# Three moves inside one slot: a VectorE normalise between two sums of squares, a ScalarE square between two gates, a TensorE mean between the values

## Chip, cores and metric

The kernel runs on one core of one Trainium2 chip. The metric is the device time of one execution in microseconds (us). The time before is the median of three runs.

## What is computed

The reference is an adaptive-layernorm block. A first attention on 8 sequences of 256 tokens and 128 channels is followed by six layers of local attention (16 heads of 64, windows of 32, each looking at itself and the window before) and a gated feed-forward. Cut to the six layers, which take nearly all of the time:

```
def attn_layer(x, Wqkv, qs, ksc, Wo):
    q, k, v = split(x @ Wqkv, 3)                    # 16 heads of 64
    q = l2norm(q) * qs ; k = l2norm(k) * ksc
    q = q * cos * scale + rotate_half(q) * sin * scale
    k = k * cos / scale + rotate_half(k) * sin / scale
    return local_attention(q, k, v) @ Wo            # softmax over 64 keys, mask

def ffn_layer(x, g, bln, W1, b1, W2, b2):
    xn = (x - mean(x)) / sqrt(var(x) + 1e-05) * g + bln
    a, gate = split(xn @ W1 + b1, 2)                # 341 hidden each
    return a * gelu(gate) @ W2 + b2

for i in range(6):
    x = attn_layer(shift_tokens(x), ...) + x
    x = ffn_layer(shift_tokens(x), ...) + x
```

## The kernel before

The work of the six layers is cut into 48 slots, one for each sequence in each layer, numbered `g`. Slot `g` is a software pipeline: it holds the queries, keys and scores of sequence-layer `g`, the projections of `g + 1`, the output of the attention of `g - 1`, the layer norm of the feed-forward of `g - 2`, and the products with W1 and W2 of `g - 3` (`LAG` is 3). A sequence has 256 tokens in two halves, `m = 0` and `m = 1`. A helper's index `(pair, m, g)` names the slot, the half and the group of eight heads.

Every engine has its own program, in an order written out by hand in a function `slot`, and inside the middle slots it runs in a hardware loop. The engines are tied together by semaphores alone, each counted up by the work that it is named after. All results of TensorE lie in eight PSUM banks that are used again several times in a slot, so that many waits say "the bank has been read".

TensorE (PE), second part of its slot: the v projection `v(g, 1)` (L822, L825, L826, into banks 0 and 1), the nine products of `values` (L1003 to L1005, three for each tile of the 341 hidden values; tile 2 goes to bank 2, tiles 0 and 1 to bank 3), the two products of `mean_of_parts` (L997, L998, bank 6), `attend(g - 1, 1, 0)` (L956, banks 0 and 1, so it waits for `v_copied`), three turns (L705) of q, k and p, `attend(g - 1, 1, 1)` (L956), the masks (L895), the scores (L907), the turn of the attention's output `turn_o(g - 1, 1)` (L705, waits for `o_normed`), the projections q and k of the next slot, `variance` (L992, bank 2), most of `project_out` (L981), and the projection `v(g + 1, 0)` (L822, bank 2 and 3), which waits for `f_log`, since the logarithm reads the variance from bank 2.

ScalarE (ACT): exponentials (L1310), the table load for gelu, the gates 0 and 1 (L1373, from bank 7), the square of q for its norm, `square_of(g + 1, 0, 0)` (L1269), gate 2 (L1373, 85 rows of bank 6), the copy of v (`copy_v`, L1302), two pieces of the next x (L1261, L1262), a further square, and the copies of the turned q, k and p (L1287, L1296, L1317). Later come `square_of(g + 1, 1, 0)` (L1269) and the logarithm of the variance (L1352, `f_log`).

VectorE (DVE): `rope_products` (L1680, L1684), each pair followed by a square on ACT; the product of the feed-forward's tile 2 (L1748), `subtract_mean` (L1740), the products of tiles 0 and 1 (L1748), `normalise(g - 1, 1, 0)` (L1721, L1724), two sums of squares (L1693), the guard (L1700), `normalise(g - 1, 1, 1)` (L1721, L1724), two `centre` (L1708, L1712), and the next `rope_products` (L1680, L1684), `add` (L1754) and `residual` (L1732).

GpSimd (POOL) adds the halves of the rotation (L468), scales by the inverse norms (L477), divides by the deviation (L504, L510) and, in two slots of each layer, also splits the next layer's weights (L492). ACT's `round_norm` (L1359) waits for L510.

Of the kernel before, what the change touches and what calls it, by code (L numbers as in the profile page):

```python
# [26 lines left out]
B, N, E = 8, 256, 128  # L27
# [21 lines left out]
LAG = 3  # L49
# [4 lines left out]
CREDIT = 8  # L54
# [18 lines left out]
def build(nc, xT, w1s, w2s, w3T, woT, cT, wmod, wqkv, scales, wo, params, w1, w2, consts, out):  # L73
    with ExitStack() as ctx:
# [17 lines left out]
        gate = sb("gate", [P, 2, B])  # L92
# [120 lines left out]
        ps = ctx.enter_context(nc.psum_tensor("ps", [P, 8, 512], F32))  # L213
# [40 lines left out]
        s = {n: sem(n) for n in names}  # L254
# [388 lines left out]
        def _(pe):  # L643
# [350 lines left out]
            def mean_of_parts(parted, f, bank, done):  # L994

                pe.wait_ge(s[parted], CREDIT + f + 1)
                pe.matmul(ps[:, bank, 0:N], mean_r[:, :], f_nl[:, :], start=True, stop=False)  # L997
                pe.matmul(ps[:, bank, 0:N], mean_r[:, :], f_nh[:, :], start=False, stop=True).then_inc(s[done], 1)  # L998

            def up(out, k, i):  # L1000

                w = slice(P * i, P * i + P)
                pe.matmul(out, w1_lo[:, k, w], f_hi[:, :], start=True, stop=False, skip_group_check=True)  # L1003
                pe.matmul(out, w1_hi[:, k, w], f_lo[:, :], start=False, stop=False, skip_group_check=True)  # L1004
                return pe.matmul(out, w1_hi[:, k, w], f_hi[:, :], start=False, stop=True, skip_group_check=True)  # L1005
# [12 lines left out]
            def gate_2(f):  # L1018
                up(ps[:, 6, 0:N], 1, 2).then_inc(s["f_gate_up"], 1)

            def values(f, ahead=True):

                if ahead:
                    q_read(2 * f + 8)
                else:
                    pe.wait_ge(s["p_copied"], CREDIT + 2 * f + 6)
                up(ps[:, 2, 0:N], 0, 2).then_inc(s["f_value_up"], 1)
                up(ps[:, 3, 0:N], 0, 0)
                up(ps[:, 3, N:2 * N], 0, 1).then_inc(s["f_value_up"], 1)

# [40 lines left out]
            def slot(g, att=True, norm=True, ff=True, ahead=True):  # L1071
                turn_q(g, 0)
                if att:
                    attend(g - 1, 0, 0)
                turn_k(g, 0)
                if att:
                    attend(g - 1, 0, 1)
                    turn_p(g - 1, 1)
                masks_before(g, att)
                scores(0, 0)  # L1080
                scores(0, 1)
                if att:
                    turn_o(g - 1, 0)
                if ahead:
                    q(g + 1, 0)
                if ff:
                    gates_01(g - LAG)
                if ahead:
                    k(g + 1, 0)
                if ff:  # L1090
                    gate_2(g - LAG)
                v(g, 1)
                if ff:
                    values(g - LAG, ahead)
                if norm:
                    pe.wait_ge(s["f_gated"], CREDIT + 3 * (g - LAG) + 3)
                    mean_of_parts("f_x_parted", g - 2, 6, "f_mean")

                if att:
                    attend(g - 1, 1, 0)  # L1100
                turn_q(g, 1, ff)
                turn_k(g, 1, ff)
                turn_p(g, 0)
                if att:
                    attend(g - 1, 1, 1)
                masks_after(g)
                scores(1, 0)
                scores(1, 1)
                if att:
                    turn_o(g - 1, 1)  # L1110
                if ahead:
                    if not att:
                        pe.wait_ge(s["v_copied"], CREDIT + 2 * g + 2)
                    q(g + 1, 1)
                    k(g + 1, 1)
                    if norm:
                        pe.wait_ge(s["centred"], CREDIT + 4 * g + 4)
                        variance(g - 2, 2)
                    if att:
                        project_out(g - 1, end=7)  # L1120
                    if norm:
                        pe.wait_ge(s["f_log"], CREDIT + g - 1)
                    v(g + 1, 0)
                    if ff:
                        q_read(2 * g + 3)
                        down_parted(g - LAG)
                    if att:
                        project_out(g - 1, first=7)
# [13 lines left out]
            g = SLOTS - 1  # L1142
# [39 lines left out]
        def _(act):  # L1182
# [204 lines left out]
            def to_exps(g, att=True, shifted=True, norm=True, ff=True, ahead=True, after=None, layer=None):  # L1387
# [15 lines left out]
                if ff:  # L1403
                    act.preload_act_table_set("gelu_and_others")
                    gate(g - LAG, 0, ps[:, 7, 0:N], 1)
                    gate(g - LAG, 1, ps[:, 7, N:2 * N], 1)
                if ahead:
                    square_of(g + 1, 0, 0)
                if ff:
                    gate(g - LAG, 2, ps[:, 6, 0:N], 2)  # L1410
                copy_v(g, 1)
                if ahead:
                    high(g + 1, 1)
# [88 lines left out]
            g = SLOTS - 1  # L1502
# [21 lines left out]
        def _(dve):  # L1524
# [232 lines left out]
            def slot(g, att=True, norm=True, ff=True, ahead=True):  # L1757
# [19 lines left out]
                    normalise(g - 1, 1, 0)  # L1777
                if ahead:
                    sum_squares(g + 1, 0, 0)
                    sum_squares(g + 1, 0, 1)  # L1780
                    guard(g + 1, 0)
                if att:
                    normalise(g - 1, 1, 1)

                centre(g, 1, 0)
                centre(g, 1, 1)
# [33 lines left out]
            g = SLOTS - 1  # L1820
# [119 lines left out]
```

## Time and profile before

| | |
|---|---|
| median of 3 runs | 1622.84 us (1622.05 to 1630.04) |
| profiled execution, its own time | 1630.08 us |
| its span, first to last instruction | 1628.3 us |
| PE busy | 1536.7 us, 94% |
| weight loads busy | 1267.4 us, 78% |
| DVE busy | 1302.9 us, 80% |
| ACT busy | 1289.3 us, 79% |
| POOL busy | 1235.0 us, 76% |
| mean granted TensorE clock | 0.977 |

The profile gives for each engine how long it was busy, and its idle times with the work that ended each. All four engines are busy for three quarters of the span or more, so each holds the others up at some place in a slot. The ends of matmuls are modelled, and a weight load overlaps the matmul before it. The slots are 29.0 to 29.3 us long, and up to 30.0 where POOL splits weights.

### The profile page before, as it was taken

The page shows a single profiled execution, that of the slowest core. Times are in us where ns is not written, and L with a number is a line of the kernel's source. Part 1 is how long each engine was busy: PE and PEld are TensorE (multiplying, and loading weights), DVE is VectorE, ACT ScalarE, POOL GpSimd, SP SyncE. Part 2 cuts the span into 40 slices and gives each one's busy share as a digit, 9 for nine tenths or more (in the row PEclk, how much of TensorE's full clock was granted, in tenths as well). Part 3 has the DMA queues.
Part 4 walks back from the last instruction along what each step waited for, and adds up shares of the span by engine and source line. Part 5 has one row for each costly group of instructions (what it writes and reads, how often), then busy time and mean ns, then how long its engine had stood idle before and what let it go on. Part 6 is the DMA issues. An engine that isn't in the chain of part 4 may idle for free.

```text
span 1628.3 us, 89556 instructions
## 1 busy us (share of the span) xinstructions
PE 1536.7 (94%) x36698; PEld 1267.4 (78%) x36698; DVE 1302.9 (80%) x1945; ACT 1289.3 (79%) x2058; POOL 1235.0 (76%) x954
## 2 busy tenths in 40 slices
PE   7898689999999999999999999999999999999986
PEld 3575578888888888888888888888888888888865
DVE  5475758888888888888888888888888888888853
ACT  5596657889788888887888888888788897888863
POOL 2201847889988889889889888889888899888841
PEclk9798789999999999999999999999999999999999
DMA  3000224322334223324233243322342223322221
GB/s 133 1 0 1 50 52 114 72 66 62 73 94 112 67 64 75 94 58 116 70 75 72 76 112 77 75 71 54 94 118 72 67 62 72 94 70 67 65 68 37
DMA packets 75874, 116.88 MB, mean 72 GB/s; under 512 B 17311, under 2 KB 27293, under 8 KB 74909
## 3 DMA queue, kind: packets, MB, share of 16 engines
q1 hardware_dynamic: 75804, 116.12, 28.5%
q8 instruction: 24, 0.39, 0.1%
q14 instruction: 46, 0.37, 0.1%
HBM read 19.17 MB, written 1.05 MB: 12 GB/s over the span
## 4 chain that ended last, share of the span: by engine, by line
PE 72%; DVE 11%; issue 8%; POOL 5%; ACT 2%; DVEq 1%; DMA 0%; POOLq 0%; ACTq 0%; SPq 0%
PE ps L705 11%; PE ps L981 9%; PE ps L822 8%; PE ps L825 7%; PE ps L826 7%; DVE norm L1693 6%; PE ps L907 5%; PE ps L956 5%; PE ps L1003 3%; PE ps L694 2%; POOL arena L477 2%; PE ps L1005 2%; PE ps L1004 2%; DVE arena L1724 2%; POOL arena L468 1%
## 5 line engine op out<-in xcount | busy, mean ns | idle before, releaser
L468 POOL TENSOR_TENSOR arena<-arena 128x1024 f32<-128x1024 f32 x192 | 457.7, 2384 | 38.7 <-DVE arena L1684 25.2
L477 POOL TENSOR_TENSOR arena<-arena,rnorm 128x1024 f32<-128x1024 f32 x192 | 361.9, 1907 | 80.6 <-ACT rnorm L1280 80.2
L705 PE MATMUL ps<-cst,arena 64*128 64x64 f32 x6656 | 289.8, 229 | 35.3 <-DVE arena L1724 7.9
L705 PEld LDWEIGHTS ps<-cst,arena 64*128 64x128 f32 x6656 | 247.8, 140 | 95.0 <-issue 83.8
L1269 ACT ACTIVATE arena<-ps 128x1024 f32<-128x1024 f32 x192 | 197.1, 1027 | 106.5 <-DVE arena L1684 104.9
L1680 DVE TENSOR_TENSOR arena<-ps,rope 128x1024 f32<-128x1024 f32 x192 | 234.1, 1219 | 27.4 <-PE ps L826 26.3
L1684 DVE TENSOR_TENSOR arena<-ps,rope 128x1024 f32<-128x1024 f32 x192 | 232.9, 1213 | 0.0
L825 PE MATMUL ps<-wqkv_lo,x_hi 128*128 128x512 f32 x576 | 230.0, 399 | 0.0
L826 PE MATMUL ps<-wqkv_hi,x_hi 128*128 128x512 f32 x576 | 229.6, 399 | 0.0
L1693 DVE TENSOR_REDUCE norm<-arena 128x16 f32<-128x1024 f32 x192 | 228.2, 1208 | 0.2 <-ACT arena L1269 0.2
L822 PE MATMUL ps<-wqkv_hi,x_lo 128*128 128x512 f32 x576 | 201.5, 431 | 0.6 <-issue 0.6
L981 PE MATMUL ps<-arena,wo_sb 128*128 128x256 f32 x768 | 183.1, 381 | 2.4 <-ACT arena L1325 2.4
L956 PE MATMUL ps<-v_sb,arena 64*32 64x66 f32 x12288 | 167.0, 227 | 4.2 <-issue 3.8
L907 PE MATMUL ps<-k_t,arena 64*32 64x64 f32 x12288 | 163.9, 227 | 6.8 <-issue 6.8
L907 PEld LDWEIGHTS ps<-k_t,arena 64*32 64x32 f32 x12288 | 142.3, 106 | 28.9 <-issue 18.0
L981 PEld LDWEIGHTS ps<-arena,wo_sb 128*128 128x128 f32 x768 | 143.1, 191 | 20.7 <-ACT arena L1325 2.8
L956 PEld LDWEIGHTS ps<-v_sb,arena 64*32 64x32 f32 x12288 | 135.8, 106 | 21.5 <-issue 4.7
L1724 DVE TENSOR_TENSOR arena<-ps,rden 128x512 f32<-128x512 f32 x192 | 132.7, 691 | 14.4
L1708 DVE TENSOR_REDUCE rmax<-ps 128x8 f32<-128x512 f32 x192 | 130.7, 681 | 14.1 <-PE ps L907 13.9
L1712 DVE TENSOR_TENSOR arena<-ps,rmax 128x512 f32<-128x512 f32 x192 | 132.7, 691 | 10.5
L825 PEld LDWEIGHTS ps<-wqkv_lo,x_hi 128*128 128x128 f32 x576 | 109.7, 190 | 26.8
L826 PEld LDWEIGHTS ps<-wqkv_hi,x_hi 128*128 128x128 f32 x576 | 109.5, 190 | 26.3
(164 smaller groups left out, 2952.3 us busy)
## 6 DMA issues: line engine op xcount, KB each, us to landing
v_sb<-v_nat SPq DMA_DIRECT2D x576, 130.0 KB
v_sb<-v_nat SPq DMA_DIRECT2D x192, 65.0 KB
wqkv_sb<-wqkv SPq DMA_DIRECT2D x6, 1536.0 KB, 6.5
v_sb<-v_sb SPq DMA_DIRECT2D x96, 65.0 KB
wo_sb<-wo SPq DMA_DIRECT2D x6, 512.0 KB, 3.9
w_sb<-w SPq DMA_DIRECT2D x6, 341.0 KB
x<-xT SPq DMA_DIRECT2D x1, 1024.0 KB, 5.1
scl<-scales SPq DMA_DIRECT2D x6, 128.0 KB, 6.2
```

The source lines that it names most:

```text
L468: pool.tensor_tensor(t_cos[:, m, j, :], t_cos[:, m, j, :], t_sin[:, j, :], ALU.add)\
L477: pool.tensor_tensor(x, x, rnorm[:, H * j:H * j + H].unsqueeze(2).to_broadcast([P, H, D]), ALU.mult).then_inc(s[done], 1)
L705: mm = pe.transpose(ps[0:width, bank + t, 64 * c:64 * c + 64], src[r], ident[r, r], tile_position=(64 * t, 0))
L822: pe.matmul(ps[:, bank + c, :], x_lo[:, m, :], wqkv_hi[:, w], start=True, stop=False)
L825: pe.matmul(ps[:, bank + c, :], x_hi[:, m, :], wqkv_lo[:, w], start=False, stop=False)
L826: mm = pe.matmul(ps[:, bank + c, :], x_hi[:, m, :], wqkv_hi[:, w], start=False, stop=True)
L907: mm = pe.matmul(ps[W * w:W * w + W, bank + c, SPAN * hh:SPAN * hh + SPAN], q_t[r, 4 * g + hh, W * w:W * w + W], k_t[r, 4 * g + hh, P * m ...
L956: mm = pe.matmul(ps[W * w:W * w + W, bank + c, ON * hh:ON * hh + ON], p_t[r, h, W * w:W * w + W], v_sb[r, m, w, VD * h:VD * h + ON], start ...
L981: mm = pe.matmul(ps[:, bank, 0:N], wo_sb[:, c, :], o_t[:, c, :], start=(c == 0), stop=(c == H // 2 - 1), skip_group_check=True)
L1680: dve.tensor_tensor(t_cos[:, m, j, :].rearrange("p (h d) -> p h d", h=H), src.rearrange("p a (h d) -> p (a h) d", h=8), tc.unsqueeze(1).to ...
L1684: dve.tensor_tensor(t_sin[:, j, :].rearrange("p (h s d) -> p h s d", h=H, s=2), src.rearrange("p a (h s d) -> p (a h) s d", h=8, s=2)[:, : ...
L1693: dve.tensor_reduce(norm2[:, H * j:H * j + H, 0], sq[:, j, :].rearrange("p (h d) -> p h d", h=H), AX.X, ALU.add).then_inc(s["normed"], 1)
```

## The change

Three things move, and one wait is counted lower. On PE `values` is cut in two: the product of tile 2 stays where it was, then come the two products of the mean, then those of tiles 0 and 1. The mean waits for two gates of the slot and not for three; gate 2 is now the second. On ACT gate 1 goes from before the square to behind gate 2, so that the square stands between gates 0 and 2. On DVE `normalise(g - 1, 1, 1)` goes from behind the two sums of squares and the guard to between the two sums.

```
@@ -1018,13 +1018,15 @@
-            def values(f, ahead=True):
+            def value_2(f, ahead=True):
 
                 if ahead:
                     q_read(2 * f + 8)
                 else:
                     pe.wait_ge(s["p_copied"], CREDIT + 2 * f + 6)
                 up(ps[:, 2, 0:N], 0, 2).then_inc(s["f_value_up"], 1)
+
+            def values_01(f):
                 up(ps[:, 3, 0:N], 0, 0)
                 up(ps[:, 3, N:2 * N], 0, 1).then_inc(s["f_value_up"], 1)
 
@@ -1091,10 +1093,12 @@
                     gate_2(g - LAG)
                 v(g, 1)
                 if ff:
-                    values(g - LAG, ahead)
+                    value_2(g - LAG, ahead)
                 if norm:
-                    pe.wait_ge(s["f_gated"], CREDIT + 3 * (g - LAG) + 3)
+                    pe.wait_ge(s["f_gated"], CREDIT + 3 * (g - LAG) + 2)
                     mean_of_parts("f_x_parted", g - 2, 6, "f_mean")
+                if ff:
+                    values_01(g - LAG)
 
                 if att:
                     attend(g - 1, 1, 0)
@@ -1403,11 +1407,11 @@
                 if ff:
                     act.preload_act_table_set("gelu_and_others")
                     gate(g - LAG, 0, ps[:, 7, 0:N], 1)
-                    gate(g - LAG, 1, ps[:, 7, N:2 * N], 1)
                 if ahead:
                     square_of(g + 1, 0, 0)
                 if ff:
                     gate(g - LAG, 2, ps[:, 6, 0:N], 2)
+                    gate(g - LAG, 1, ps[:, 7, N:2 * N], 1)
                 copy_v(g, 1)
@@ -1777,10 +1781,11 @@
                     normalise(g - 1, 1, 0)
                 if ahead:
                     sum_squares(g + 1, 0, 0)
+                if att:
+                    normalise(g - 1, 1, 1)
+                if ahead:
                     sum_squares(g + 1, 0, 1)
                     guard(g + 1, 0)
-                if att:
-                    normalise(g - 1, 1, 1)
 
                 centre(g, 1, 0)
```

On PE, in the loop's body, from the last value products to the third attend, the program before reads:

```order
L1003 MATMUL ps<-f_hi,w_lo 128x256
L1004 MATMUL ps<-f_lo,w_hi 128x256
L1005 MATMUL ps<-f_hi,w_hi 128x256
L1096 ISA
L997 MATMUL ps<-f_nl,mean_r 128x256 [waits f_x_parted,f_gated]
L998 MATMUL ps<-f_nh,mean_r 128x256
L935 ISA
L936 REGISTER_ALU [waits v_moved]
L941 REGISTER_ALU [waits p_copied]
L956 MATMUL ps<-v_sb,arena 32x66 [waits v_copied]
L956 MATMUL ps<-v_sb,arena 32x66 x31
L705 MATMUL ps<-cst,arena 128x64 [waits f_centred,q_scaled,f_gated]
```

and the changed one:

```order
L1005 MATMUL ps<-f_hi,w_hi 128x256
L1098 ISA
L997 MATMUL ps<-f_nl,mean_r 128x256 [waits f_x_parted,f_gated]
L998 MATMUL ps<-f_nh,mean_r 128x256
L1003 MATMUL ps<-f_hi,w_lo 128x256
...
L1005 MATMUL ps<-f_hi,w_hi 128x256
...
L956 MATMUL ps<-v_sb,arena 32x66 [waits v_copied]
L956 MATMUL ps<-v_sb,arena 32x66 x31
L860 REGISTER_ALU [waits q_scaled]
L705 MATMUL ps<-cst,arena 128x64 [waits f_gated,f_centred]
```

The two rows of the mean stand six matmuls earlier, and a register operation (L860) stands ahead of the turn behind the attend, for which the listing before needed none.

On ACT, in the loop's body, from the first gate to the copy of v (L1302 before, L1306 now), the program before reads:

```order
L1373 ACTIVATE f_g<-ps,par 128x256 [waits f_gate_up]
L1373 ACTIVATE f_g<-ps,par 128x256 [waits f_gate_up,f_parted,p_h_loaded]
L1267 ISA
L1268 ISA [waits roped]
L1269 ACTIVATE arena<-ps 128x1024 [waits normed]
L1372 REGISTER_ALU [waits f_parted,p_h_loaded]
L1373 ACTIVATE f_g<-ps,par 85x256 [waits f_gate_up]
L1301 ISA [waits v_proj]
L1302 ACTIVATE v_nat<-ps 128x8x2x64 [waits v_moved]
```

and the changed one (its lines are numbered 4 higher, so that L1373 is L1377 and L1269 is L1273):

```order
L1377 ACTIVATE f_g<-ps,par 128x256 [waits f_gate_up]
L1271 ISA
L1272 ISA [waits roped]
L1273 ACTIVATE arena<-ps 128x1024 [waits normed]
L1376 REGISTER_ALU [waits f_parted,p_h_loaded]
L1377 ACTIVATE f_g<-ps,par 85x256 [waits f_gate_up]
L1377 ACTIVATE f_g<-ps,par 128x256 [waits f_gate_up,f_parted,p_h_loaded]
L1305 ISA [waits v_proj]
L1306 ACTIVATE v_nat<-ps 128x8x2x64 [waits v_moved]
```

The full-size gate that stood ahead of the square is now the last instruction ahead of the copy of v.

On DVE, in the loop's body, from the multiply of `normalise(g - 1, 1, 0)` to the first maximum of `centre`, the program before reads:

```order
L1724 TENSOR_TENSOR arena<-ps,rden 128x2x4x64 [waits o_turned]
L1691 REGISTER_ALU
L1692 REGISTER_ALU [waits squared]
L1693 TENSOR_REDUCE norm<-arena 128x16 [waits guarded]
L1691 REGISTER_ALU
L1693 TENSOR_REDUCE norm<-arena 128x16 [waits guarded,squared]
L1700 TENSOR_REDUCE normg<-norm 128x32 [waits logged,normed]
L1717 REGISTER_ALU
L1721 RECIPROCAL rden<-ps 128x8 [waits attended]
L1724 TENSOR_TENSOR arena<-ps,rden 128x2x4x64 [waits o_turned,recip]
L1705 REGISTER_ALU
L1708 TENSOR_REDUCE rmax<-ps 128x2x4 [waits scored]
```

and the changed one (L1721 is L1725 here, L1693 is L1697, L1708 is L1712):

```order
L1728 TENSOR_TENSOR arena<-ps,rden 128x2x4x64 [waits o_turned]
L1695 REGISTER_ALU
L1696 REGISTER_ALU [waits squared]
L1697 TENSOR_REDUCE norm<-arena 128x16 [waits guarded]
L1721 REGISTER_ALU
L1725 RECIPROCAL rden<-ps 128x8 [waits attended]
L1728 TENSOR_TENSOR arena<-ps,rden 128x2x4x64 [waits o_turned,recip]
L1695 REGISTER_ALU
L1697 TENSOR_REDUCE norm<-arena 128x16 [waits guarded,squared]
L1704 TENSOR_REDUCE normg<-norm 128x32 [waits logged,normed]
L1709 REGISTER_ALU
L1712 TENSOR_REDUCE rmax<-ps 128x2x4 [waits scored]
```

The reciprocal, which waits for `attended`, stands between the two reductions, and the second reduction and the guard stand between it and the centring.

## Rows read from the trace of the kernel before

**Rows 1.** List of waits, whole span: us in total, times, longest us.

```profile
PEld ps L1003 <- ACT arena L1269: 16.2, 44, 0.4
...
PE ps L705 <- DVE arena L1724: 7.9, 38, 0.5
```

**Rows 2.** Timeline of ACT, slot A: start us, us, what, count.

```profile
807.71 0.84 ACT L1373 ACTIVATE f_g<-ps,par 128x256 f32<-128x256 f32 x2
808.44 1.03 ACT L1269 ACTIVATE arena<-ps 128x1024 f32<-128x1024 f32 x1
809.35 0.47 ACT L1373 ACTIVATE f_g<-ps,par 85x256 f32<-85x256 f32 x1
809.70 1.05 ACT L1302 ACTIVATE v_nat<-ps 128x1024 f32<-128x1024 f32 x1
```

**Rows 3.** Timeline of DVE, slot A: start, us, what [idle before <- releaser].

```profile
806.92 1.22 DVE L1684 TENSOR_TENSOR arena<-ps,rope 128x1024 f32<-128x1024 f32 x1
...
811.29 0.42 DVE L1740 TENSOR_TENSOR f_a<-f_a,ps 128x256 f32<-128x256 f32 x1 [0.50 <-PE ps L998]
...
813.34 2.33 DVE L1693 TENSOR_REDUCE norm<-arena 128x16 f32<-128x1024 f32 x2
815.71 0.22 DVE L1700 TENSOR_REDUCE normg<-norm 128x32 f32<-128x64 f32 x1
815.84 0.20 DVE L1721 RECIPROCAL rden<-ps 128x8 f32<-128x8 f32 x1
816.08 0.69 DVE L1724 TENSOR_TENSOR arena<-ps,rden 128x512 f32<-128x512 f32 x1
816.68 0.68 DVE L1708 TENSOR_REDUCE rmax<-ps 128x8 f32<-128x512 f32 x1
...
819.38 1.23 DVE L1680 TENSOR_TENSOR arena<-ps,rope 128x1024 f32<-128x1024 f32 x1
...
829.61 1.21 DVE L1693 TENSOR_REDUCE norm<-arena 128x16 f32<-128x1024 f32 x1
```

**Rows 4.** Timeline of PE, slot A.

```profile
811.02 0.86 PE L956 MATMUL ps<-v_sb,arena 64*32 64x66 f32 x64
...
813.81 0.86 PE L956 MATMUL ps<-v_sb,arena 64*32 64x66 f32 x64
...
816.91 0.72 PE L705 MATMUL ps<-cst,arena 64*128 64x64 f32 x16 [0.19 <-DVE arena L1724]
```

**Rows 5.** Timeline of ACT, end of slot A.

```profile
821.86 1.02 ACT L1269 ACTIVATE arena<-ps 128x1024 f32<-128x1024 f32 x1 [1.74 <-DVE arena L1684]
822.78 0.38 ACT L1352 ACTIVATE f_a<-ps 128x256 f32<-128x256 f32 x1
```

**Rows 6.** Timeline of the weight loads, end of slot A.

```profile
823.70 0.41 PEld L822 LDWEIGHTS ps<-wqkv_hi,x_lo 128*128 128x128 f32 x2
```

**Rows 7.** Timelines of DVE, ACT and PE, slot B.

```profile
895.30 1.22 DVE L1684 TENSOR_TENSOR arena<-ps,rope 128x1024 f32<-128x1024 f32 x1
...
896.63 1.03 ACT L1269 ACTIVATE arena<-ps 128x1024 f32<-128x1024 f32 x1
...
899.22 0.86 PE L956 MATMUL ps<-v_sb,arena 64*32 64x66 f32 x64
```

**Rows 8.** Timelines of PE and DVE, an early slot.

```profile
255.79 0.87 PE L956 MATMUL ps<-v_sb,arena 64*32 64x66 f32 x64
...
256.69 0.21 DVE L1721 RECIPROCAL rden<-ps 128x8 f32<-128x8 f32 x1 [0.37 <-PE ps L956]
```

**Rows 9.** Timeline of ACT where its layer loop jumps back.

```profile
760.53 1.14 ACT L1310 ACTIVATE arena<-arena 128x512 f32<-128x512 f32 x2
763.94 1.02 ACT L1269 ACTIVATE arena<-ps 128x1024 f32<-128x1024 f32 x1 [2.27 <-DVE arena L1684]
```

**Rows 10.** Timeline of ACT after the slots with split weights.

```profile
887.01 0.42 ACT L1359 ACTIVATE f_hi<-f_a 128x256 fp32r<-128x256 f32 x1 [1.43 <-POOL f_a L510]
```

More of the change, by code:

```diff
@@ L1019, in gate_2, with value_2 @@
                 up(ps[:, 6, 0:N], 1, 2).then_inc(s["f_gate_up"], 1)
-            def values(f, ahead=True):
+            def value_2(f, ahead=True):
                 if ahead:
@@ L1027, in values, with values_01 @@
                 up(ps[:, 2, 0:N], 0, 2).then_inc(s["f_value_up"], 1)
+            def values_01(f):
                 up(ps[:, 3, 0:N], 0, 0)
@@ L1093, in slot @@
                 if ff:
-                    values(g - LAG, ahead)
+                    value_2(g - LAG, ahead)
                 if norm:
-                    pe.wait_ge(s["f_gated"], CREDIT + 3 * (g - LAG) + 3)
+                    pe.wait_ge(s["f_gated"], CREDIT + 3 * (g - LAG) + 2)
                     mean_of_parts("f_x_parted", g - 2, 6, "f_mean")
+                if ff:
+                    values_01(g - LAG)
                 if att:
@@ L1405, in to_exps @@
                     gate(g - LAG, 0, ps[:, 7, 0:N], 1)
-                    gate(g - LAG, 1, ps[:, 7, N:2 * N], 1)
                 if ahead:
@@ L1410, in to_exps @@
                     gate(g - LAG, 2, ps[:, 6, 0:N], 2)
+                    gate(g - LAG, 1, ps[:, 7, N:2 * N], 1)
                 copy_v(g, 1)
@@ L1779, in slot @@
                     sum_squares(g + 1, 0, 0)
+                if att:
+                    normalise(g - 1, 1, 1)
+                if ahead:
                     sum_squares(g + 1, 0, 1)
                     guard(g + 1, 0)
-                if att:
-                    normalise(g - 1, 1, 1)
                 centre(g, 1, 0)
```

## The prediction

> **What bounds the kernel now.** I read the list of waits first, then the timelines of PE, VectorE (DVE), ScalarE (ACT) and GpSimd through single slots, then the chain that ended last through the same stretches. The loop runs 48 slots; 44 of them have every stage. They repeat to a few hundredths of a microsecond, so one slot, read closely, gives the whole. All clock times below are from the slot at 801 to 831 us ("slot A") unless I say otherwise.
>
> PE is nearly full, and the list of waits shows the two small holes that this change is near: the weight load of the value products behind the ACT square, 16.2 us over 44 slots, 0.37 each, and the last turn of o behind DVE's normalise, 7.9 over 38, 0.21 each [rows 1]. The chain runs through PE to the mean, then through DVE: DVE waits 0.50 for the mean [rows 3], then works without a pause to the normalise that ends at 816.08 + 0.69 = 816.77, and PE starts the turn at 816.91 [rows 3, 4]. From this I take 0.14 as the price of a handover on which PE really waits.
>
> Three times of PE carry the sum. S is the start of the third attend (L956, 811.02), A that of the fourth (813.81), V the load of the next v projection (L822, 823.70) [rows 4, 6]. So A is S + 2.79 and V is S + 12.68. V comes behind the wait for f_log: the logarithm (L1352) ends at 822.78 + 0.38 = 823.16 [rows 5], and has 0.54 to spare.
>
> There are two kinds of slot. In A the square (L1269) could start when DVE's rope product ends, 806.92 + 1.22 = 808.14 [rows 3], but the two gates hold ACT until 808.44 [rows 2]. In slot B (885 to 915 us) the rope product ends at 895.30 + 1.22 = 896.52 and the square starts at 896.63: DVE is what it waits for, with a handover of 0.11 [rows 7]. Read slot by slot in the same way, 18 of the 44 are like A and 26 like B.
>
> **ACT.** One gate moves behind the square. It took 0.84 - 0.47 = 0.37 of ACT's queue [rows 2]. In A the square starts at 808.14 + 0.11 = 808.25, 0.19 sooner; in B nothing is gained. But copy_v (L1302) stands behind gate 1 now, and PE's third attend waits for copy_v, which frees its banks. From the square's start to copy_v's start was 809.70 - 808.44 = 1.26 [rows 2]; with the gate it is 1.63, copy_v takes 1.05, the handover 0.14: S comes 2.82 after the start of the square. In A that is 811.07, 0.05 later than now. In B it is 896.63 + 2.82 = 899.45, against 899.22 [rows 7], 0.23 later. The handover has not been seen at this place. Its lower bound is nothing, its upper 0.37, the mean hole in front of the value products [rows 1]; I take the 0.14 of the turn, also a wait for an elementwise result at the head of a packed group.
>
> Behind copy_v on ACT stand the next x_hi, a square and the copies of q and k. They slip by at most 0.37, and only where ACT had no pause of its own does that reach anyone.
>
> **PE.** The mean moves ahead of six of the value matmuls. It still needs gate 2, which read its bank: square start + (809.35 - 808.44) + 0.47 + 0.14 = 1.52 after the square's start [rows 2]. PE now goes from the square's end to the third attend in 811.02 - 809.47 = 1.55, so it is at that attend 2.58 after the square's start [rows 2, 4], or 2.68 with a 0.10 wait for gate 2. Both are below 2.82: this wait lies inside the one for copy_v and costs nothing; without that cover it is 0.10 a slot. The order listing shows one more register operation before the following turn. A register operation has no time of its own in the trace: between nothing and the 0.14 of a whole handover, and I take nothing.
>
> **DVE.** The mean arrives some 0.7 sooner, so the 0.50 wait goes [rows 3]. That is worth nothing by itself, because DVE now meets a wait it did not have. Normalise (1,1) moves ahead of one reduction and the guard, and it needs the fourth attend. In an early slot, where DVE really waited, it started 256.69 - 255.79 = 0.90 after the attend's first matmul [rows 8]. So it starts at A + 0.90, 814.71 or a little later, where today it starts at 815.84 with DVE full until then [rows 3]. The new normalise is early enough to take away PE's hole at the turn of o, at most 0.21. The price is behind it: reduction and guard are now after the wait and not before.
>
> From A, in DVE's own rows [rows 3]: 0.90 to the reciprocal, 0.24 to the multiply, 0.60 to the next operation, 1.25 for one reduction (1.21 and 0.04 to the guard), 0.13 to the centring: A + 3.12. Today it is 816.68 - 813.81 = A + 2.87. Then 2.70 to the rope product, 819.38 to 821.86 = 2.48 to ACT's square, 822.78 + 0.38 - 821.86 = 1.30 to the end of the logarithm, 0.14 to PE: V can be at A + 9.74, that is S + 12.53 [rows 3, 5]. Today V is S + 12.68. So f_log becomes the limit, and of the hole that closes at the turn only 0.15 arrives at V.
>
> **The sum.** An A slot: 811.07 + 12.53 = 823.60 against 823.70, 0.10 less, 18 of them, -1.8 us. A plain B slot: 899.45 + 12.53 = 911.98 against 899.22 + 12.68 = 911.90, 0.08 more; 26 less 5 less 10 (below) is 11 of them, +0.9 us.
>
> Five slots end ACT's inner part with the jump back of its layer loop: the exponentials end at 760.53 + 1.14 = 761.67 and the next square only starts at 763.94, after a pause of 2.27, the longest of its kind [rows 9]. What is late at the centring goes through to f_log there. The centring is late by 0.23 + 0.25 = 0.48; I take 0.40, as a little slack is left: +2.0 us.
>
> Five pairs of slots hold GpSimd's weight splits, and GpSimd then sets the time: ACT waits 1.43 for it in round_norm at 887.01 [rows 10]. Its train starts from the reciprocal deviation behind f_log. The logarithm ended 12.14 after S (823.16 - 811.02); it will end at S + 2.79 + 9.60 = S + 12.39 with an S that is 0.23 later, so 0.48 late: +2.4 us. The start and the drain change by a few tenths and I count nothing.
>
> Together -1.8 + 0.9 + 2.0 + 2.4 = +3.5 us. The profiled execution took 1630.08 us with a span of 1628.3, so it would be 1633.6; the median of the runs is 1622.84, 7 us lower, with one run at 1630.04 as long as the profiled one. I carry the difference over to the median: 1626.3, rounded to 1626.5. About 0.5%, 8 us, is what a measurement of this kernel can tell from no change.
>
> **A rule weighed.** The Trainium skill, page "Perfetto Trace Analysis", section "Optimization Strategy", says to find the gaps on the most contended engine and to let what blocks them start sooner. The change does that to both holes of PE, and by the rule alone it would be faster by the size of the holes. The trace names the same holes, but also what stands 0.54 us behind one of them, so I keep the rule as the case for the second rival.
>
> **The rivals.** First, slower (chance 0.28). Everything late on DVE reaches PE: the 0.48 of the centring, in all 44 slots, is 21 us, 1644. The place is the wait for the centring in front of the second k projection, and for f_log in front of v; the mechanism is that DVE stands idle for the fourth attend. It decides from 0.10 a slot more than I count (8 - 3.5 us over 44 slots). For it speaks that the new chain from A to V has no slack at all, and that the handover behind copy_v may be 0.37; against it that the rope product starts 2.70 after the centring only because DVE is in order, and PE's own work from the turn to V is long.
>
> Second, faster (chance 0.14): the holes close and stay closed. Both are 16.2 + 7.9 = 24 us [rows 1], which would be 1599; with the 0.14 to 0.21 at the turn alone, 6 to 9 us, 1614 to 1617. It needs copy_v not to hold the third attend, so a handover of nearly nothing, and f_log to be on time. Against it: by rows f_log is the limit even where S does not move, and then an average slot gains 0.15, 6.6 us.
>
> Third, the forecast, no measurable change (chance 0.58), 1619 to 1630 by itself. That the change does not do what it says can be left out: the order listing shows all three moves in the loop's body.
>
> **How the numbers follow.** The handover at copy_v between 0 and 0.37 moves the sum by -6 to +10 us; the extra register operation adds 0 to 6. That gives 1620 to 1640 around the sum; towards the faster rival I reach to 1614, towards the slower to 1641, and leave out its last part and the 1599. Faster 0.14, same 0.58, slower 0.28.
>
> **What would show it.** In the changed profile: the 16.2 us of the value load fall only in the A slots (to about 0.2 each there); the wait of DVE for the mean is gone; a new DVE wait for L956 of some 0.6 appears in 44 slots; PE no longer waits for DVE's multiply at the turn; PE's weight load of v waits for the logarithm in nearly every slot; attend starts 2.8 after the square starts. I am wrong if the third attend starts less than 2.7 after the square, if f_log still has 0.3 to spare, or if PE waits for the centring before k.

## The result and the profile after

| | before | changed |
|---|---|---|
| median, range (10 runs each, same chip) | 1625.05 us (1622.05 to 1630.51) | 1615.92 us (1614.08 to 1623.23) |
| profiled span | 1628.3 us | 1614.0 us |
| first to last mean product (L998), 47 of them | 1351.8 us | 1341.2 us |

The ratio is 0.9939, with a 95% interval of 0.9922 to 0.9957: the changed kernel is 0.6% faster. The forecast was no measurable change. The span also holds a start that differs by up to 8 us between profiles of any two kernels here (the first mean product stands at 214.7 to 222.7 us), so the stretch in the table's last row says more than the span.

The page of the changed kernel, first the span and the busy time of each engine, then the granted clock in tenths over 40 slices:

```profile
span 1614.0 us, 89556 instructions
PE 1508.1 (93%) x36698; PEld 1247.9 (77%) x36698; DVE 1305.1 (81%) x1945; ACT 1285.5 (80%) x2058; POOL 1233.4 (76%) x954
...
PEclk9899799999999999999999999999999999999989
```

The number of instructions is as before, and the mean granted clock is 0.980 where it was 0.977. PE was busy for 1536.7 us before and is now for 1508.1: no matmul went away, so part of what was booked as busy was waiting.

The list of waits, against [rows 1] (engine and line, what it waited for, us in total, times, longest; L1269 is now L1273, L1721 is L1725):

```profile
DVE rden L1725 <- PE ps L956: 33.8, 58, 4.8
...
PEld ps L1003 <- ACT arena L1273: 13.1, 44, 0.4
...
PE ps L956 <- ACT v_nat L1306: 6.7, 42, 0.2
...
PE ps L822 <- ACT f_a L1356: 2.5, 4, 0.6
```

The row of the last turn behind L1724 in [rows 1] is gone, and DVE's wait for the mean too. DVE waits for the fourth attend instead, PE waits for the copy of v in 42 slots, and in 4 places PE waits for the logarithm. The value load waits 3.1 us less, which would be 0.17 in each of the prediction's 18 A slots.

One slot of the changed kernel, ACT first (start, duration, what), against [rows 2]:

```profile
798.52 1.03 ACT L1273 ACTIVATE arena<-ps 128x1024 f32<-128x1024 f32 x1
799.44 0.82 ACT L1377 ACTIVATE f_g<-ps,par 85x256 f32<-85x256 f32 x2
800.15 1.03 ACT L1306 ACTIVATE v_nat<-ps 128x1024 f32<-128x1024 f32 x1
...
803.89 1.02 ACT L1300 ACTIVATE k_t<-ps 128x1024 f32<-128x1024 f32 x1
...
812.91 0.38 ACT L1356 ACTIVATE f_a<-ps 128x256 f32<-128x256 f32 x1
```

PE in the same slot, against [rows 4], with the weight load of [rows 6] in a fence of its own:

```profile
801.33 0.86 PE L956 MATMUL ps<-v_sb,arena 64*32 64x66 f32 x64 [0.15 <-ACT v_nat L1306]
802.12 1.70 PE L705 MATMUL ps<-cst,arena 64*128 64x64 f32 x48
803.75 0.87 PE L956 MATMUL ps<-v_sb,arena 64*32 64x66 f32 x64
805.00 0.29 PE L895 MATMUL ps<-mask_bf,place_bf 32*128 32x256 bf16 x4 [0.39 <-issue]
...
806.68 0.71 PE L705 MATMUL ps<-cst,arena 64*128 64x64 f32 x16
```

```profile
813.46 0.41 PEld L822 LDWEIGHTS ps<-wqkv_hi,x_lo 128*128 128x128 f32 x2
```

DVE in the same slot, against [rows 3]:

```profile
800.98 0.41 DVE L1744 TENSOR_TENSOR f_a<-f_a,ps 128x256 f32<-128x256 f32 x1
801.31 0.87 DVE L1752 SCALAR_TENSOR_TENSOR f_g<-ps,par,f_g 128x256 f32<-128x256 f32 x2
...
804.65 0.21 DVE L1725 RECIPROCAL rden<-ps 128x8 f32<-128x8 f32 x1 [0.28 <-PE ps L956]
804.89 0.69 DVE L1728 TENSOR_TENSOR arena<-ps,rden 128x512 f32<-128x512 f32 x1
805.50 1.21 DVE L1697 TENSOR_REDUCE norm<-arena 128x16 f32<-128x1024 f32 x1
806.74 0.22 DVE L1704 TENSOR_REDUCE normg<-norm 128x32 f32<-128x64 f32 x1
806.88 0.68 DVE L1712 TENSOR_REDUCE rmax<-ps 128x8 f32<-128x512 f32 x1
```

The reader is to take the prediction's three times from these rows. S is 801.33, and 801.33 - 798.52 = 2.81 after the square. A is 803.75, which is S + 2.42, where it was S + 2.79 before [rows 4]. V is 813.46, S + 12.13, where it was S + 12.68 [rows 4, 6]. The group of 48 matmuls between the two attends holds the three turns of q, k and p, 16 matmuls each, and lasts 1.70. What PE did in that group before, and at the masks behind it:

```profile
811.97 1.92 PE L705 MATMUL ps<-cst,arena 64*128 64x64 f32 x48
...
814.85 0.29 PE L895 MATMUL ps<-mask_bf,place_bf 32*128 32x256 bf16 x4 [0.17 <-issue]
```

the products of DVE that end beside that group, and ACT's copy of the turned k:

```profile
811.62 0.87 DVE L1748 SCALAR_TENSOR_TENSOR f_g<-ps,par,f_g 128x256 f32<-128x256 f32 x2
```

```profile
813.73 1.02 ACT L1296 ACTIVATE k_t<-ps 128x1024 f32<-128x1024 f32 x1
```

and, still before the change, in the early slot of [rows 8]:

```profile
256.59 1.70 PE L705 MATMUL ps<-cst,arena 64*128 64x64 f32 x48
258.21 0.86 PE L956 MATMUL ps<-v_sb,arena 64*32 64x66 f32 x64
```

The same 48 matmuls took 1.92 in slot A and 1.70 in the early one, whose A was 258.21 - 255.79 = S + 2.42. They also started 0.95 after the attend (811.97 - 811.02) and not 0.80. No row names a wait at either place. Together that is 0.37 by which PE was late at the fourth attend in a typical slot, and the change took it away.

**What of it reaches V.** Not all of the 0.37 does. The masks (L895) behind the fourth attend wait for ACT's copies of the turned q and k. They start 0.10 after the copy of k ends: 803.89 + 1.02 = 804.91 and 805.00 now, 813.73 + 1.02 = 814.75 and 814.85 before. The distance is the same in nearly every slot of every kernel here. From S the masks came at 3.83 and come at 3.67, only 0.16 earlier; the rest of the 0.37 became a longer pause ahead of them, 0.39 where it was 0.17.

The turn of o is the second place. Before, it waited for DVE's normalise and started at S + 5.89 [rows 4]; now it starts 0.15 after the last score, at 806.68, S + 5.35. From the turn of o to the weight load of v PE needs 6.78 (806.68 to 813.46), and needed 6.79 before (816.91 to 823.70 [rows 4, 6]). So V moved because the turn of o did: by 0.15 for the masks, 0.11 because the scores stand closer together (why is not shown), and 0.26 because the wait for the normalise is gone.

### The profile page after: what moved, and what is told of

It is laid out like the page before. It is cut to its first block, busy times and chain, and to the rows that moved or that the text cites. A ratio compares the mean times of both kernels' runs of the same rounds, so it can differ in the third digit from the quotient of the medians.

```text
span 1614.0 us, 89556 instructions
## 1 busy us (share of the span) xinstructions
PE 1508.1 (93%) x36698; PEld 1247.9 (77%) x36698; DVE 1305.1 (81%) x1945; ACT 1285.5 (80%) x2058; POOL 1233.4 (76%) x954
## 4 chain that ended last, share of the span: by engine, by line
PE 75%; issue 11%; ACT 9%; DVE 3%; ACTq 1%; POOL 0%; DMA 0%; DVEq 0%; SPq 0%; POOLq 0%
PE ps L705 15%; PE ps L981 10%; PE ps L956 9%; PE ps L907 8%; PE ps L822 7%; PE ps L825 6%; PE ps L826 6%; ACT v_nat L1306 3%; PE ps L694 2%; ACT f_g L1377 2%; PE ps L992 1%; DVE arena L1688 1%; ACT arena L1329 1%; PE ps L1068 1%; PE ps L1070 1%
## 5 line engine op out<-in xcount | busy, mean ns | idle before, releaser
L705 PE MATMUL ps<-cst,arena 64*128 64x64 f32 x6656 | 279.7, 229 | 25.1 <-issue 9.4
L705 PEld LDWEIGHTS ps<-cst,arena 64*128 64x128 f32 x6656 | 237.0, 140 | 79.8 <-issue 62.3
L1273 ACT ACTIVATE arena<-ps 128x1024 f32<-128x1024 f32 x192 | 196.9, 1026 | 115.9 <-DVE arena L1688 102.5
L1697 DVE TENSOR_REDUCE norm<-arena 128x16 f32<-128x1024 f32 x192 | 232.1, 1209 | 0.2 <-ACT arena L1273 0.2
L907 PE MATMUL ps<-k_t,arena 64*32 64x64 f32 x12288 | 159.3, 228 | 10.0 <-issue 10.0
L1712 DVE TENSOR_REDUCE rmax<-ps 128x8 f32<-128x512 f32 x192 | 131.0, 683 | 15.2 <-PE ps L907 14.9
L1314 ACT ACTIVATE arena<-arena 128x512 f32<-128x512 f32 x192 | 114.3, 623 | 18.6 <-DVE arena L1716 18.6
```

Source lines behind the costliest of these rows:

```text
L705: mm = pe.transpose(ps[0:width, bank + t, 64 * c:64 * c + 64], src[r], ident[r, r], tile_position=(64 * t, 0))
L907: mm = pe.matmul(ps[W * w:W * w + W, bank + c, SPAN * hh:SPAN * hh + SPAN], q_t[r, 4 * g + hh, W * w:W * w + W], k_t[r, 4 * g + hh, P * m ...
L1697: dve.tensor_reduce(norm2[:, H * j:H * j + H, 0], sq[:, j, :].rearrange("p (h d) -> p h d", h=H), AX.X, ALU.add).then_inc(s["normed"], 1)
```

## The experiments

All were timed beside the kernel before on their chip (its medians in the four batches: 1627.82, 1626.62, 1627.74, 1627.81). The times inside a slot are medians over 44 slots, in us from S: t is the start of the turns behind the third attend, A the fourth attend, mask the masks, o the turn of o, cen the first centring, log the end of the logarithm, V the weight load of v. V* is the median of V over the 4 slots where ACT's layer loop jumps back.

| kernel | ratio (95%) | median | S - square | t | A | mask | o | cen | log | V | V* |
|---|---|---|---|---|---|---|---|---|---|---|---|
| before | 1 |  | 2.59 | 0.94 | 2.79 | 3.83 | 5.89 | 5.66 | 12.13 | 12.67 | 12.77 |
| changed | 0.9939 (0.9922 to 0.9957) | 1615.92 | 2.81 | 0.79 | 2.42 | 3.68 | 5.36 | 5.56 | 11.97 | 12.14 | 13.07 |
| changed again | 0.9933 (0.9912 to 0.9955) | 1614.72 | 2.81 | 0.79 | 2.42 | 3.68 | 5.36 | 5.56 | 11.97 | 12.14 | 13.08 |
| mean only | 0.9891 (0.9869 to 0.9914) | 1611.13 | 2.58 | 0.80 | 2.43 | 3.68 | 5.49 | 5.25 | 11.72 | 12.26 | 12.44 |
| gate only | 0.9980 (0.9962 to 0.9998) | 1623.38 | 2.81 | 0.79 | 2.60 | 3.68 | 5.67 | 5.44 | 11.91 | 12.45 | 12.72 |
| normalise only | 0.9960 (0.9944 to 0.9977) | 1621.25 | 2.59 | 0.94 | 2.79 | 3.83 | 5.59 | 5.93 | 12.34 | 12.46 | 13.45 |
| mean and normalise | 0.9900 (0.9875 to 0.9925) | 1612.07 | 2.58 | 0.80 | 2.43 | 3.68 | 5.37 | 5.56 | 11.97 | 12.16 | 13.10 |
| subtraction last | 1.0088 (1.0055 to 1.0121) | 1639.58 | 2.58 | 1.57 | 3.20 | 4.45 | 6.14 | 5.57 | 12.38 | 12.92 | 12.86 |
| copy before gate | 0.9908 (0.9883 to 0.9933) | 1611.64 | 2.58 | 0.80 | 2.50 | 3.69 | 5.41 | 5.66 | 12.11 | 12.23 | 13.16 |
| the same, normalise back | 0.9915 (0.9887 to 0.9944) | 1612.12 | 2.58 | 0.80 | 2.50 | 3.70 | 5.60 | 5.37 | 11.87 | 12.40 | 12.60 |
| wait per gate | 0.9889 (0.9872 to 0.9906) | 1609.79 | 2.59 | 0.80 | 2.50 | 3.69 | 5.41 | 5.66 | 12.11 | 12.23 | 13.12 |
| the same, normalise back | 0.9896 (0.9877 to 0.9916) | 1610.92 | 2.59 | 0.80 | 2.50 | 3.69 | 5.48 | 5.25 | 11.72 | 12.26 | 12.58 |
| square first | 0.9911 (0.9890 to 0.9932) | 1612.45 | 2.58 | 0.80 | 2.43 | 3.69 | 5.38 | 5.56 | 11.97 | 12.17 | 13.10 |
| the same, normalise back | 0.9903 (0.9885 to 0.9920) | 1612.44 | 2.58 | 0.80 | 2.43 | 3.69 | 5.48 | 5.25 | 11.72 | 12.27 | 12.62 |

**The parts one by one.** The first has only PE's part, with the wait for all three gates kept (ACT's order is that of before):

```
                     value_2(g - LAG, ahead)
                 if norm:
                     pe.wait_ge(s["f_gated"], CREDIT + 3 * (g - LAG) + 3)
                     mean_of_parts("f_x_parted", g - 2, 6, "f_mean")
+                if ff:
+                    values_01(g - LAG)
```

> Only TensorE's part: the mean stands between the products of value tile 2 and of tiles 0 and 1 and still waits for all three gates; ScalarE and VectorE as before. Theory (the turns between the third and the fourth attend waited for VectorE's subtraction and products, which the late mean held up): the distance from the third to the fourth attend falls from 2.79 to about 2.42 us, the third attend stays 2.58 after the square's start, VectorE is some 0.35 us earlier up to the normalise, so the distance from the third attend to v's weight load falls from 12.68 to about 12.3: 12 to 15 us less than before, about 1611. Rival (the gain comes from the normalise that moved ahead of a reduction): attend to attend falls too or not, but TensorE still waits for the normalise at the turn of o, and the time stays within 3 us of before, 1622 to 1628.

Measured: 0.9891, more than the whole change gives. A row of PE shows why:

```profile
800.93 0.86 PE L956 MATMUL ps<-v_sb,arena 64*32 64x66 f32 x64
801.73 1.71 PE L705 MATMUL ps<-cst,arena 64*128 64x64 f32 x48
803.37 0.86 PE L956 MATMUL ps<-v_sb,arena 64*32 64x66 f32 x64
```

The turns start at S + 0.80 and last 1.71, and A is S + 2.44. Neither gate nor normalise is needed for that: it comes from the earlier mean.

What carries the gain to V here is again the turn of o. DVE, then PE:

```profile
805.51 0.69 DVE L1728 TENSOR_TENSOR arena<-ps,rden 128x512 f32<-128x512 f32 x1
```

```profile
806.36 0.71 PE L705 MATMUL ps<-cst,arena 64*128 64x64 f32 x16
```

The normalise ends at 805.51 + 0.69 = 806.20 and the turn starts 0.16 later, so PE still waits for DVE. But DVE no longer loses its 0.50 at the mean, and the turn comes 0.40 earlier than in the kernel before (5.49 against 5.89 in the median), V 0.41 earlier. The unchanged normalise was a consumer of the wait for the mean as well.

The second has only ACT's part:

```
                     gate(g - LAG, 0, ps[:, 7, 0:N], 1)
-                    gate(g - LAG, 1, ps[:, 7, N:2 * N], 1)
                 if ahead:
                     square_of(g + 1, 0, 0)
                 if ff:
                     gate(g - LAG, 2, ps[:, 6, 0:N], 2)
+                    gate(g - LAG, 1, ps[:, 7, N:2 * N], 1)
```

> Only ScalarE's part: gate 1 behind gate 2, so behind the square; TensorE and VectorE as before. Both theories: v's copy is the last thing ahead of the third attend, which comes 2.81 us after the square's start where it was 2.58; attend to attend stays 2.79 and attend to v's load 12.68. The 26 slots in which the square waited for VectorE are 0.23 longer, the others 0 to 0.05: 4 to 7 us more than before, about 1630. If this part were what makes the changed kernel faster, it would be 1616.

Measured: 0.998, no measurable change by the bound of 0.5%, where a slower kernel was expected. The later S is there, 2.81 after the square, but t fell from 0.95 to 0.79 and A from 2.79 to 2.6:

```profile
803.75 0.85 PE L956 MATMUL ps<-v_sb,arena 64*32 64x66 f32 x64 [0.16 <-ACT v_nat L1302]
804.53 1.88 PE L705 MATMUL ps<-cst,arena 64*128 64x64 f32 x48
```

PE arrives later, and what it waited for without a name is then less late: the loss of 0.22 is given back almost whole. That was the first hint that A - S holds a wait. The turn of o shows the same: it still waits for the normalise, and from the square's start it comes at 2.81 + 5.67 = 8.48, as before the change (2.59 + 5.89 = 8.48).

The third has only DVE's part (`normalise(g - 1, 1, 1)` between the two sums), the fourth both PE's and DVE's without ACT's:

```
                     sum_squares(g + 1, 0, 0)
+                if att:
+                    normalise(g - 1, 1, 1)
+                if ahead:
                     sum_squares(g + 1, 0, 1)
                     guard(g + 1, 0)
-                if att:
-                    normalise(g - 1, 1, 1)
```

> Only VectorE's part: the normalise between the two sums of squares; TensorE and ScalarE as before. Theory of the turns: attend to attend stays 2.79, the turn of o no longer waits, but the logarithm ends at 12.39 after the third attend and v's load comes at about 12.53 instead of 12.68: 3 to 6 us less than before, about 1620. Rival (the normalise is the gain): 1614 to 1617 as the changed kernel.

> TensorE's and VectorE's part together, ScalarE as before. Theory of the turns: attend to attend 2.42, attend to v's load 12.14 as in the changed kernel, but the third attend 2.58 after the square and not 2.81. So about 0.2 us a slot less than the changed kernel, 1605 to 1610. Rival (ScalarE's move is needed for the gain, as it lets the square start sooner): no better than the changed kernel, 1616 or more.

Measured: 0.996 and 0.990. Alone, the normalise leaves A at S + 2.79 and brings V to 12.46 (the prediction's 12.53), 0.12 behind the logarithm: there the logarithm is the limit. On top of the mean it is worth nothing measurable: 0.9900 against 0.9891, intervals overlapping, and 1612.07 us against the 1605 to 1610 that were expected. Its V is 0.10 lower in the median and its V* 0.66 higher (13.10 against 12.44) in four slots. The jump slot of the normalise-only kernel shows this, ACT's rows, then PE's:

```profile
756.53 1.02 ACT L1269 ACTIVATE arena<-ps 128x1024 f32<-128x1024 f32 x1 [2.69 <-issue]
757.45 0.38 ACT L1352 ACTIVATE f_a<-ps 128x256 f32<-128x256 f32 x1
```

```profile
757.95 0.73 PE L822 MATMUL ps<-wqkv_hi,x_lo 128*128 128x512 f32 x2 [0.68 <-ACT f_a L1352]
```

PE waits 0.68 for the logarithm there, which ends at 757.45 + 0.38 = 757.83, and starts 0.12 after it; the same place had no listed wait before.

**Is DVE's subtraction what the turn waits for?** The first turn of the group, that of q, waits for `f_centred` and `f_gated` (the order listing ahead of the prediction). In this kernel the mean is early as in the first, but the subtraction is behind the two products on DVE:

```
-                if norm:
-                    subtract_mean(g - 2)
                 if ff:
                     product(g - LAG, 0, ps[:, 3, 0:N], 2)
                     product(g - LAG, 1, ps[:, 3, N:2 * N], 2)
+                if norm:
+                    subtract_mean(g - 2)
```

> The kernel with the mean alone moved (e1_mean_only), in which VectorE now takes the products of value tiles 0 and 1 first and subtracts the mean behind them. TensorE's order is that of e1. Theory (the turn of q waits for the subtraction): the subtraction ends some 1.25 us after the third attend starts, so the turn starts at 1.4 to 1.5 instead of 0.80, the masks at about 4.3 instead of 3.69, the turn of o at about 6.0, v's load at about 12.8, and the time goes up by 0.5 us a slot, to 1628 to 1636. Rival (the place of the mean among TensorE's products is what shortens the turns, not VectorE): turn at 0.80, attend to attend 2.43, 1608 to 1614 as e1.

Measured: 1.0088, 1639.58 us, slower, somewhat above what was expected. DVE, then PE:

```profile
811.58 0.41 DVE L1744 TENSOR_TENSOR f_a<-f_a,ps 128x256 f32<-128x256 f32 x1
```

```profile
810.68 0.87 PE L956 MATMUL ps<-v_sb,arena 64*32 64x66 f32 x64
812.25 1.70 PE L705 MATMUL ps<-cst,arena 64*128 64x64 f32 x48 [0.70 <-DVE f_a L1744]
```

The subtraction ends at 811.58 + 0.41 = 811.99 and the turns start 0.26 later, with the wait now named. In the kernel before, it ends at 811.29 + 0.42 = 811.71 [rows 3] and the turns start at 811.97: again 0.26. There the hole was only 0.15, and no row named it. This settles the 0.15 at the start of the turns. It is also the part that goes on to the masks: with t 0.77 later than in mean only, they come 0.77 later and V 0.66 later.

The other 0.22 is inside the group. The turn of k waits in the program for `f_prod`, DVE's three products. In the kernel before, the last of them ends at 811.62 + 0.87 = 812.49 and the first matmul of k's turn starts at 812.59. These 0.10 stand in all 44 slots of before, of gate only and of normalise only. With the products first, as here, or with an early mean, k's turn has nothing to wait for, and the group lasts 1.70 where nothing else holds it. From the start of q's turn to that of k's it is then 0.54 and not 0.63: 0.09 of the 0.22. The other 0.13 lie behind it, 0.58 from k's turn to p's and 0.64 from there to the attend, where it is 0.50 and 0.59 otherwise; why is not shown.

**The copy of v ahead of gate 1.** This should keep the changed kernel's early gate 2 and give back the 0.23 of S. DVE's product of tile 2 needs then only two gates:

```
                     gate(g - LAG, 2, ps[:, 6, 0:N], 2)
-                    gate(g - LAG, 1, ps[:, 7, N:2 * N], 1)
                 copy_v(g, 1)
+                if ff:
+                    gate(g - LAG, 1, ps[:, 7, N:2 * N], 1)
```

> The changed kernel with one thing different: ScalarE copies v ahead of gate 1, and VectorE's product of tile 2 waits for two gates instead of three. Theory (the copy of v behind gate 1 is what holds the third attend): the third attend comes 2.58 to 2.6 us after the square's start instead of 2.81, in slots of both kinds, the rest as in the changed kernel (attend to attend 2.42, v's load at 12.14): 0.2 us less in 39 slots than the changed kernel, 1605 to 1610. Rival (something on TensorE itself holds the third attend): 2.8, about 1616.

> As e5_copy_before_gate, but VectorE's normalise is back behind both sums of squares and the guard, as before the change. Theory: v's load comes 0.1 later after the third attend in plain slots (12.25 against 12.14), but the five slots in which ScalarE's layer loop jumps back no longer lose 0.6 to 0.7 us; so within 2 us of e5 and 2 to 4 us below e1_mean_only, 1606 to 1610. Rival (the normalise's new place is needed): 4 us or more above e5.

> The changed kernel itself once more, so that it shares the runs of before with the others: ratio to before 0.992 to 0.996 by every theory.

Measured: 0.9908, 0.9915, and 0.9933 for the changed kernel on the same chip. S is 2.58 after the square again, but A is S + 2.5 and not 2.42. The medians, 1611.64 and 1612.12 us, lie above the ranges expected (1605 to 1610 and 1606 to 1610). The three intervals overlap, so that this order beats the changed one is likely and not shown. One theory of the missing 0.08 was that k's turn waits for the products and these for the third gate. The next two let the product of tile 0 wait for two gates only:

```
-                    product(g - LAG, 0, ps[:, 3, 0:N], 2)
+                    product(g - LAG, 0, ps[:, 3, 0:N], 2, gates=2)
```

> As e5_copy_before_gate, but VectorE's product of value tile 0 also waits for two gates only, so that just the last product waits for gate 1. In e5 attend to attend was 2.50 us with the turn of q at 0.80 as in the changed kernel, where it was 2.42. Theory (the turn of k waits for the products): attend to attend falls back to 2.42 to 2.44, v's load to about 12.15, 0.05 to 0.08 us a slot less than e5, 2 to 3 us in all, 1605 to 1611. Rival (the 2.50 comes from something else, such as ScalarE being later): 2.50 again, the same time as e5.

> As e9_wait_per_gate with VectorE's normalise back behind both sums of squares and the guard. Theory: attend to attend 2.42 to 2.44, the logarithm some 0.35 us earlier than in e9 but the turn of o 0.1 later, the slots with the jump of ScalarE's layer loop 0.7 us shorter than in e9; within 2 us of e9, 1605 to 1611.

Measured: 0.9889 and 0.9896, with A still at 2.5. The theory fell. ACT's and PE's rows of the first gave another:

```profile
829.81 1.03 ACT L1273 ACTIVATE arena<-ps 128x1024 f32<-128x1024 f32 x1
```

```profile
829.93 1.77 PE L705 MATMUL ps<-cst,arena 64*128 64x64 f32 x48
```

The square ends at 830.84, 0.91 into a group that should last 1.70. The gate behind the copy pushes the square back, and the turn of p goes to the bank that it reads: its first matmul starts 0.14 after that end. So the square went ahead of the two pieces of x:

```
-                    high(g + 1, 1)
                     square_of(g + 1, 0, 1)
+                    high(g + 1, 1)
```

> As e9_wait_per_gate, but ScalarE does the square of k (square_of(g + 1, 0, 1)) ahead of the two pieces of the next x and not behind them. Theory formed from e9 (the turn of p waits for that square, which ended at 830.84 with the turn due at 831.02, and a wait of this kind takes 0.26 to be acted on): the square ends 0.65 us earlier after the third attend, attend to attend falls from 2.50 and 2.57 to 2.42 to 2.44. Rival (the lengthened turns come from elsewhere): 2.50 again. The time: 0 to 4 us below e9 if GpSimd, which gets the next x 0.9 us later, has the slack; above e9 if it has not.

> As e10_per_gate_normalise_back with the same exchange on ScalarE as in e11_square_before_high. Theory: attend to attend 2.42 to 2.44; the time 0 to 4 us below e10 on the same condition, and within 2 us of e11.

Measured: A is S + 2.42 in both, and PE's group lasts 1.70 again:

```profile
829.02 0.86 PE L956 MATMUL ps<-v_sb,arena 64*32 64x66 f32 x64
829.81 1.70 PE L705 MATMUL ps<-cst,arena 64*128 64x64 f32 x48
```

So the square was what the group waited for. The total did not follow: 0.9911 and 0.9903 against 0.9889 and 0.9896, overlapping intervals. From the first to the last mean product the two take 1335.9 and 1335.0 us, the two before them 1337.1 and 1337.6, and mean only takes 1334.5. The table shows where the 0.08 a slot goes. It ends ahead of the masks, which wait for ACT and come at 3.69 with A at 2.50 and at 2.43. With the normalise back, the turn of o waits for DVE as in mean only (5.48 in both) and V stays, 12.26 and 12.27. With the early normalise, the logarithm hangs on A (12.11 and 11.97), and V falls from 12.23 to 12.17. Mean only is as fast as any version tried, and it is the smallest edit.

## Why the prediction was wrong, step by step

**The step that failed** is the price of DVE's 0.50 wait for the mean, which the prediction called "worth nothing by itself". It was worth all of the gain: mean only, the edit that takes it away and moves nothing on ACT or DVE, has a ratio of 0.9891. With that step went "A is S + 2.79" as a time of PE's own, in the paragraph on S, A and V and again in the sum, where V became S + 2.79 + 9.74 = 12.53. A is S + 2.42 without the wait. The late mean reached PE at three places: through the subtraction at the turn of q, through the products at the turn of k, and through the normalise at the turn of o. The prediction knew only the last and followed DVE only from there.

The prediction also sized PE's gain at the turn of o too small. It allowed "at most 0.21" for the hole there, and the turn came 0.53 earlier after S (5.89 to 5.36).

Measured, V is S + 12.14, and 2.42 + 9.74 = 12.16. That the two agree is partly luck. The prediction's chain through the logarithm holds from A on: it ends at 11.97, and with the 0.12 seen where PE waits for it, V could be at 12.09. But PE's own way, which the prediction did not add up, is 5.36 + 6.78 = 12.14 and just the longer of the two.

**The sum again.** From the square's start to V it was 2.59 + 12.67 = 15.26 and is 2.81 + 12.14 = 14.95: 0.31 less in a B slot, and in an A slot another 0.19 for the earlier square, 0.50. The jump slots are 4 and not 5: the profile of before has four such pauses of 2.25 to 2.30 on ACT. There it is 2.81 + 13.07 = 15.88 against 2.59 + 12.77 = 15.36, 0.52 more. The 5 pairs with weight splits took 59.19 and take 59.27, 0.08 more. So 18 x -0.50 + 12 x -0.31 + 4 x 0.52 + 5 x 0.08 = -10.2. The medians differ by 9.1, the stretch from the first to the last mean by 10.6.

**Right.** S comes 2.81 after the square's start (forecast 2.82), and PE waits there for the copy of v, 42 times. The 0.14 taken for that handover was right (0.15). The mean's wait for gate 2 is hidden. The square starts behind the rope product in every slot, and the value load's wait falls by 3.1 us in all, about what 0.19 in 18 slots gives (3.4). From A it is 3.13 to the centring (forecast 3.12) and 9.55 to the end of the logarithm (forecast 9.60). The turn of o no longer waits for the normalise. The jump slots were forecast 0.40 late and are 0.52 late.

**Off.** PE's weight load of v was to wait for the logarithm in nearly every slot. It does in the 4 jump slots, 0.12 behind it. In the plain slots it comes 0.17 behind, 6.78 after the turn of o as in the kernel before: PE's own work is the limit there, and the logarithm has some 0.05 to spare. DVE's new wait for the fourth attend was forecast as 0.6 and is 0.28 in the slot shown, since A came 0.37 earlier. The pairs with weight splits were forecast 0.48 late each, +2.4 us, and are 0.08 late, +0.4 us; the logarithm, at 11.97 in the plain slots, was to be at 12.39. That this is the reason was not tried. The extra register operation ahead of the turn costs nothing that shows: the turns start at 0.79 with it, and at 0.80 without it in the early slot of [rows 8].

**The rivals.** The slower one is refuted: from S the centring is earlier than before, 5.56 against 5.66. The rule of the Trainium skill, page "Perfetto Trace Analysis", section "Optimization Strategy", that what blocks the gaps of the most contended engine should start sooner, stood behind the faster rival. The trace agrees with its direction, 9.1 us less. The rival's 1614 to 1617 for the turn of o alone holds the measured 1615.92, and that hole did close and stay closed. But the size agrees by luck: the rival took 0.14 to 0.21 a slot and no loss at S, where V came 0.53 earlier after S and S 0.22 later, and about half of the 0.53 came from places that the list of waits did not hold. Of the two listed holes, normalise alone gave 0.4%, the gate alone 0.2%.

**Against its own parts,** the change is worse than its best one. Gate 1 behind the square costs 0.23 at S (2.81 against 2.58 in mean and normalise) and gives back 0.19 only in the 18 A slots. With it the kernel is at 0.9933 to 0.9939, without it (mean and normalise) at 0.9900. The intervals, 0.9922 to 0.9957 and 0.9875 to 0.9925, overlap by a hair, so this is likely and not proved. Mean only (0.9869 to 0.9914) lies clear of the first of them, but overlaps by a hair with that of changed again.

## What to carry to other kernels

Before a stretch between two matmul groups is taken as the engine's own time, compare it with the shortest copy of the same stretch in the same trace: 1.92 against 1.70 for 48 equal matmuls was there to be read ahead of the change. Then follow what is saved to the next wait: of 0.37 saved at the fourth attend, 0.15 passed the masks. When a wait of an engine goes away, go through every consumer of what that engine does next, and not only the one at which the profile shows a hole: PE's turns of q, k and o all hung on DVE's wait for the mean. Try the parts of a combined change alone; here one of three held all of the gain, and another took some away.

## What was unexpected of the hardware

A wait at the head of PE's turns behind DVE cost 0.26 from the end of DVE's instruction to the first matmul, in two kernels (811.99 to 812.25, and 811.71 to 811.97), where the last turn of o cost 0.14 [rows 3, 4] and the copy of v 801.33 - 801.18 = 0.15. Other handovers to PE were shorter still: 0.10 from ACT's copy of k to the masks and from DVE's last product to the turn of k, 0.12 from the logarithm to the projection. Why the one is dearer was not tried. The pause of 0.15 in front of PE's turns stands as no wait in the profile of before, though one of 0.15 in front of the attend does in the changed one; and inside a group of 48 matmuls 0.22 of pauses were booked as busy. ACT's pause at its layer loop's jump back grew from 2.27 [rows 9] to 2.69 in the jump slot of normalise only; the cause is open, and most of it, 1.74 in a plain slot [rows 5], is there without a jump.
